# A mixture-of-experts kernel: first expert layer with the weight's blocks as the stationary operand

## The edit

The first expert layer takes a 128 x 128 block of w1 as the stationary operand and the 128 tokens of the tile as the moving one, so that its result has the hidden features on the partitions already. VectorE's copy and the eight transposes of the result are gone, and relu reads the four banks of the product (two tiles of them by turns), one tile earlier than before. Since weights whose place is known only at run time are now read from one of two fixed buffers (`w1_cur`), SyncE loads the tile's w1, 1 MB, for each tile in two halves of 512 KB, as soon as the tile two before has used that half; the load of all of w1 ahead of the loop is gone. `hT` has two buffers. On SyncE the stores and loads of the long convolution's strips come after the last of these loads in program order.

```diff
--- before.py
+++ after.py
@@ -116,8 +116,7 @@
         Xf = X[:, :, :].rearrange("p i d -> p (i d)")
         xg = [carve(Xf, at, D) for _ in range(2)]
         xgT = [carve(Xf, at, KT, P) for _ in range(2)]
-        h_raw = carve(Xf, at, H)
-        hT = carve(Xf, at, HT, P)
+        hT = [carve(Xf, at, HT, P) for _ in range(2)]
         y_out = [carve(Xf, at, D) for _ in range(2)]
         B2 = carve(Xf, at, E * D)
 
@@ -222,6 +221,7 @@
         psum = [ctx.enter_context(nc.psum_tensor(f"bank{k}", [P, 2, 512], F32)) for k in range(4)]
 
 
+        w1_cur = [W1[:, k * KT * H:(k + 1) * KT * H].rearrange("p (k n) -> p k n", k=KT) for k in range(2)]
         Xr = W1[:, 0:NT * D]
         flip = W2[:, E * HT * D - P:]
 
@@ -240,8 +240,8 @@
 
 
 
-        ACT_CREDITS = ("hT_ready",)
-        PE_CREDITS = ("y_done", "down_done")
+        ACT_CREDITS = ("hT_ready", "hT_ready")
+        PE_CREDITS = ("y_done", "y_done", "down_done")
         DVE_CREDITS = ("y_biased", "conv_read0", "conv_read1", "k_step")
 
         @block.sync
@@ -271,9 +271,6 @@
             sp.wait_ge(s("rows_zero"), 1)
             sp.dma_start(x1_rows[DUMMY:DUMMY + P, :], zero_rows).then_inc(s("x1_stored"), 16)
             sp.dma_start(x2_rows[DUMMY:DUMMY + P, :], zero_rows).then_inc(s("x1_stored"), 16)
-            for e in range(E):
-                sp.dma_start(W1[:, e * KT * H:(e + 1) * KT * H].rearrange("p (k n) -> p k n", k=KT),
-                             w1[e].rearrange("(k p) n -> p k n", p=P)).then_inc(s("w1_in"), 16)
             sp.wait_ge(s("abc_ready"), 3)
             for e in range(E):
                 sp.dma_start(W2[:, e * HT * D:(e + 1) * HT * D].rearrange("p (k n) -> p k n", k=HT),
@@ -287,6 +284,23 @@
             sp.wait_ge(s("x1_stored"), 16 * (2 + 2 * (NT // 4)))
             sp.wait_ge(s("x1_transposed"), NT // 4)
             sp.dma_start(B2, b2.rearrange("(a e) n -> a (e n)", a=1).broadcast_to([P, E * D])).then_inc(s("b2_in"), 16)
+
+            def expert_up(t, k, first=False):
+                e = sp.value_load(tile_expert[0:1, bass.ds(t, 1)], min_val=0, max_val=E - 1)
+                rows = w1[bass.ds(e, 1)].rearrange("a (k p) n -> p (a k) n", p=P)
+                for hb in range(2):
+                    if not first:
+                        sp.wait_ge(s("h_done"), 2 * t + (hb - 3))
+                    sp.dma_start(w1_cur[k][:, :, 512 * hb:512 * hb + 512],
+                                 rows[:, :, 512 * hb:512 * hb + 512]).then_inc(s(f"w1_in{k}{hb}"), 16)
+
+            sp.wait_ge(s("experts_ready"), 1)
+            for t in range(2):
+                expert_up(t, t, first=True)
+            with sp.Fori(2, SLOT_TILES - 2, 2) as t2:
+                for k in range(2):
+                    expert_up(t2 + k, k)
+            expert_up(SLOT_TILES - 1, 0)
 
             sp.wait_ge(s("k_step"), STEPS // LAG * K_TILES + 1)
             sp.dma_start(k_rows, kseq[:, 0:P + L]).then_inc(s("k_stored"), 16)
@@ -304,7 +318,7 @@
             for g in range(NT // 4):
                 sp.dma_start(X[:, 4 * g:4 * g + 4, :], x2_tiles[:, 4 * g:4 * g + 4, :]).then_inc(s(f"x2_in{g}"), 16)
 
-            sp.wait_ge(s("y_done"), SLOT_TILES + 1)
+            sp.wait_ge(s("y_done"), SLOT_TILES + 2)
             for m, w in enumerate((w_gate, w_up)):
                 sp.dma_start(wgu[m][:, 0:FT - 1, :], w[0:(FT - 1) * P, :].rearrange("(r p) n -> p r n", p=P)
                              ).then_inc(s("wq_in"), 16)
@@ -568,14 +582,14 @@
             def expert(t):
                 return act.value_load(tile_expert[0:1, bass.ds(t, 1)], min_val=0, max_val=E - 1)
 
-            def relu(t):
+            def relu(t, k):
                 e = expert(t)
                 act.wait_ge(s("y_done"), t + 1)
                 for hb in range(2):
-                    act.wait_ge(s("h_transposed"), 2 * t + hb + 1)
+                    act.wait_ge(s("h_done"), 2 * t + hb + 1)
                     for q in range(4 * hb, 4 * hb + 4):
-                        last = nc.scalar.activation(hT[:, q, :], bank(4 + hb)[:, P * (q % 4):P * (q % 4 + 1)], ACT.Relu,
-                                                    bias=b1T[:, bass.ds(e * HT + q, 1)])
+                        last = nc.scalar.activation(hT[k][:, q, :], bank(2 + 2 * k + hb)[:, P * (q % 4):P * (q % 4 + 1)],
+                                                    ACT.Relu, bias=b1T[:, bass.ds(e * HT + q, 1)])
                     last.then_inc(s("hT_ready"), 1)
 
             def x_cols(t, k):
@@ -592,12 +606,12 @@
             act.wait_ge(s("table_ready"), 1)
             x_cols(0, 0)
             x_cols(1, 1)
+            relu(0, 0)
             with act.Fori(0, SLOT_TILES - 2, 2) as t2:
                 for k in range(2):
-                    relu(t2 + k)
+                    relu(t2 + k + 1, 1 - k)
                     x_cols(t2 + k + 2, k)
                     scale(t2 + k, k)
-            relu(SLOT_TILES - 1)
             scale(SLOT_TILES - 1, 0)
 
 
@@ -815,29 +829,25 @@
                     last = nc.tensor.transpose(bank(0)[:, P * kt:P * kt + P], xg[k][:, P * kt:P * kt + P], ident[:, :])
                 last.then_inc(s("xg_used"), 1)
 
-            def h_cols(t):
-                for hb in range(2):
-                    pe.wait_ge(s("h_ready"), 2 * t + hb + 1)
-                    pe.wait_ge(s("hT_ready"), 2 * t + 1)
-                    for q in range(4):
-                        last = nc.tensor.transpose(bank(4 + hb)[:, P * q:P * q + P],
-                                                   h_raw[:, (4 * hb + q) * P:(4 * hb + q + 1) * P], ident[:, :])
-                    last.then_inc(s("h_transposed"), 1)
-
-            def up(t, k, e):
+            def up(t, k, loads, first=False):
                 pe.wait_ge(s("xgT_ready"), t + 1)
                 for hb in range(2):
-                    for kt in range(KT):
-                        last = nc.tensor.matmul(bank(2 + hb), xgT[k][:, kt, :],
-                                                W1[:, bass.ds(e * (KT * H) + (kt * H + hb * 512), 512)],
-                                                start=(kt == 0), stop=(kt == KT - 1))
+                    pe.wait_ge(s(f"w1_in{k}{hb}"), loads)
+                    if not first:
+                        pe.wait_ge(s("hT_ready"), 2 * t + hb - 1)
+                    for q in range(4):
+                        for kt in range(KT):
+                            last = nc.tensor.matmul(bank(2 + 2 * k + hb)[:, P * q:P * q + P],
+                                                    w1_cur[k][:, kt, (4 * hb + q) * P:(4 * hb + q + 1) * P],
+                                                    xgT[k][:, kt, :], start=(kt == 0), stop=(kt == KT - 1))
                     last.then_inc(s("h_done"), 1)
 
-            def down(t, e):
-                pe.wait_ge(s("hT_ready"), 2 * t + 3)
+            def down(t, k, e):
                 pe.wait_ge(s("y_biased"), t + 1)
                 for q in range(HT):
-                    last = nc.tensor.matmul(bank(6)[:, 0:D], hT[:, q, :], W2[:, bass.ds(e * (HT * D) + q * D, D)],
+                    if q % 4 == 0:
+                        pe.wait_ge(s("hT_ready"), 2 * t + 3 + q // 4)
+                    last = nc.tensor.matmul(bank(6)[:, 0:D], hT[k][:, q, :], W2[:, bass.ds(e * (HT * D) + q * D, D)],
                                             start=(q == 0), stop=(q == HT - 1))
                 last.then_inc(s("y_done"), 1)
 
@@ -845,27 +855,23 @@
                 return pe.value_load(tile_expert[0:1, bass.ds(t, 1)], min_val=0, max_val=E - 1)
 
             pe.wait_ge(s("table_ready"), 1)
-            pe.wait_ge(s("w1_in"), 16 * E)
-            e0 = pe.value_load(tile_expert[0:1, 0:1], min_val=0, max_val=E - 1)
             x_rows(0, 0, 1)
             pe.wait_ge(s("xgT_ready"), 1)
             x_rows(1, 1, 1)
-            up(0, 0, e0)
+            up(0, 0, 16, first=True)
             pe.wait_ge(s("w2_in"), 16 * E)
             with pe.Fori(0, SLOT_TILES - 2, 2) as t2:
                 for k in range(2):
                     t = t2 + k
-                    h_cols(t)
-                    up(t + 1, 1 - k, expert(t + 1))
+                    up(t + 1, 1 - k, t2 * 8 + 16 * (k + 1))
 
                     pe.wait_ge(s(f"gathered{k}"), t2 * 8 + 32)
                     pe.wait_ge(s("xgT_ready"), t + 2)
                     for kt in range(KT):
                         last = nc.tensor.transpose(bank(0)[:, P * kt:P * kt + P], xg[k][:, P * kt:P * kt + P], ident[:, :])
                     last.then_inc(s("xg_used"), 1)
-                    down(t, expert(t))
-            h_cols(SLOT_TILES - 1)
-            down(SLOT_TILES - 1, expert(SLOT_TILES - 1))
+                    down(t, k, expert(t))
+            down(SLOT_TILES - 1, 0, expert(SLOT_TILES - 1))
 
 
             pe.wait_ge(s("flip_ready"), 1)
@@ -1181,7 +1187,7 @@
             for e in range(1, E - 1):
                 link(V.scalar_tensor_tensor(out=r_tx[:, e % 2, :], in0=iota[:, 0:TAB], scalar=r_e[:, 1, e:e + 1],
```

(11 more changed lines are left out.)

## The program it belongs to

```python
x = _layernorm(x + _L0_attn_ref(x, ...))   # depthwise conv + selective scan
x = _layernorm(x + _L0_ffn_ref(x, ...))    # the experts, below
x = _layernorm(x + _L1_attn_ref(x, ...))   # long convolution over the sequence
x = _layernorm(x + _L1_ffn_ref(x, ...))    # fp4-quantized gated MLP

def _L0_ffn_ref(x, gate_w, gate_b, w1, b1, w2, b2):    # w1 [8, 256, 1024], w2 [8, 1024, 256]
    logits = x_flat @ gate_w.T + gate_b
    probs = jax.nn.softmax(logits * ROUTE_SCALE, axis=-1)
    topk_vals, topk_idx = jax.lax.top_k(probs, TOPK)   # TOPK = 2
    ...
    h = jax.nn.relu(jnp.einsum('nd,edh->neh', x_flat, w1) + b1)
    y = jnp.einsum('neh,eho->neo', h, w2) + b2
    out_flat = jnp.einsum('ne,neo->no', dense_gate, y)
```

## Baseline

| | before |
|---|---|
| time, median of 3 runs | 1242.5 us |
| profiled execution, span | 1241.4 us |
| PE busy | 1124.0 us (91%), 5205 instructions |
| PE weight loads busy | 811.2 us (65%), 5206 instructions |
| VectorE busy | 777.5 us (63%) |
| ScalarE busy | 387.7 us (31%) |
| GpSimd busy | 501.6 us (40%) |
| moved by DMA | 94.56 MB, mean 76 GB/s |
| chain that ended last | PE 83%, DVE 9% |

### Its profile

The page is one execution under the profiler, slowest core; times in us unless marked ns, Lnnn a source line. Parts: engine busy times, 40 slices in busy tenths (PEclk is TensorE's granted clock), DMA queues, the critical chain, the costliest instruction groups (busy, mean ns, idle before and its releaser), DMA issues.

```text
span 1241.4 us, 24863 instructions
## 1 busy us (share of the span) xinstructions
PE 1124.0 (91%) x5205; PEld 811.2 (65%) x5206; DVE 777.5 (63%) x3988; ACT 387.7 (31%) x1051; POOL 501.6 (40%) x677
## 2 busy tenths in 40 slices
PE   4759397999999999999999899499996999999996
PEld 4744254666677766666776566279994666766764
DVE  6776793555555555555555454545556889999984
ACT  3336002333333333333333233310003233333332
POOL 1012182333333333333333233300003788888873
PEclk7658698999999999999999899699998999999998
DMA  8377100221222122211222523768830000000000
GB/s 297 128 248 265 64 0 22 34 34 30 33 34 32 31 34 34 34 31 32 34 30 43 161 34 68 226 220 285 274 118 0 5 17 17 13 17 14 16 17 22
DMA packets 58962, 94.56 MB, mean 76 GB/s; under 512 B 6348, under 2 KB 45912, under 8 KB 58808
## 3 DMA queue, kind: packets, MB, share of 16 engines
q1 hardware_dynamic: 45208, 75.38, 18.3%
q0 software_dynamic: 13728, 18.88, 9.4%
HBM read 71.80 MB, written 22.45 MB: 76 GB/s over the span
## 4 chain that ended last, share of the span: by engine, by line
PE 83%; DVE 9%; issue 2%; DMA 2%; ACT 2%; POOL 1%; SPq 0%; DVEq 0%; ACTq 0%; POOLq 0%
PE bank L840 20%; PE bank L831 19%; PE bank L943 12%; PE bank L894 10%; PE bank L969 7%; PE bank L823 5%; PE bank L955 2%; DVE W L1047 2%; PE bank L864 1%; PE bank L755 1%; PE bank L720 1%; DVE stats L1110 1%; DMA x_rows<-X,scatter_ids 1%; PE bank L808 1%; PE bank L776 1%
## 5 line engine op out<-in xcount | busy, mean ns | idle before, releaser
L840 PE MATMUL bank<-W,X 128*128 x1136 | 262.5, 385 | 3.6 <-ACT X L577 3.0
L831 PE MATMUL bank<-W,X 128*128 x568 | 257.1, 595 | 0.3 <-issue 0.3
L840 PEld LDWEIGHTS bank<-W,X 128*128 128x128 f32 x1136 | 213.9, 193 | 31.9 <-issue 4.7
L1211 DVE SCALAR_TENSOR_TENSOR kprod<-kseq,a_lag 64x64 f32<-64x64 f32 x1120 | 178.3, 213 | 9.7 <-issue 9.7
L1219 DVE COPY X<-bank 128x512 f32<-128x512 f32 x142 | 98.2, 692 | 126.9 <-PE bank L831 126.9
L831 PEld LDWEIGHTS bank<-W,X 128*128 128x128 f32 x568 | 103.1, 192 | 103.3 <-issue 103.3
L577 ACT ACTIVATE X<-bank,b1T 128x128 f32<-128x128 f32 x568 | 154.5, 383 | 36.8 <-issue 31.7
L943 PE MATMUL bank<-W 128*128 128x352 f32 x512 | 159.8, 466 | 0.9 <-ACT W L629 0.9
L393 POOL DMA_INDIRECT x_rows<-X,scatter_ids x71 | 113.7, 1601 | 60.0 <-POOL scatter_ids L390 60.0
L943 PEld LDWEIGHTS bank<-W 128*128 128x128 f32 x512 | 96.4, 193 | 50.3 <-issue 2.4
L1224 DVE TENSOR_TENSOR X<-bank,X 128x256 f32<-128x256 f32 x71 | 30.2, 425 | 155.9 <-PE bank L840 155.9
(11 more groups left out here) (219 smaller groups left out, 1484.3 us busy)
## 6 DMA issues: line engine op xcount, KB each, us to landing
W<-in_L_ffn_w SPq DMA_DIRECT2D x16, 1024.0 KB, 11.9
R<-k_rows SPq DMA_DIRECT2D x32, 512.0 KB, 6.4
W<-k_rows SPq DMA_DIRECT2D x32, 512.0 KB, 5.9
x_rows<-X SPq DMA_DIRECT2D x16, 512.0 KB, 4.2
X<-in_L_attn_x SPq DMA_DIRECT2D x8, 512.0 KB, 6.7
X<-x_rows SPq DMA_DIRECT2D x8, 512.0 KB, 7.4
out<-X SPq DMA_DIRECT2D x32, 128.0 KB, 1.7
X<-x_rows,gather_ids POOLq DMA_INDIRECT x73, 2.8
```

Of the source, the lines that this page charges most:

```text
L831: last = nc.tensor.matmul(bank(2 + hb), xgT[k][:, kt, :], W1[:, bass.ds(e * (KT * H) + (kt * H + hb * 512), 512)], start=(kt == 0), stop=( ...
L840: last = nc.tensor.matmul(bank(6)[:, 0:D], hT[:, q, :], W2[:, bass.ds(e * (HT * D) + q * D, D)], start=(q == 0), stop=(q == HT - 1))
L1211: last = V.scalar_tensor_tensor(out=kprod[:, u, :], in0=kseq[:, bass.ds(t * STEPS + (P + lo), KD)], scalar=1.0, in1=a_lag[:, u, 1:], op0=A ...
```

## A guess before measuring

GpSimd's cycle of at least 7.35 us plus landing delay was to replace TensorE as the limit: likeliest period about 7.95 us, a gain of 71 x 0.06 = 4 us, so 1238 us, range 1200 to 1288.

## Measured

The kernel now needs 14.6% more time.

The changed kernel takes 1423.6 us (median of 4 runs, 1420.09 to 1428.89) against 1242.4 us, a ratio of 1.146 with a 95% interval of 1.143 to 1.150: 181 us slower. The forecast was 1238 us, at most 1288 us.

The account below looks back on a forecast made before the run.

Parts of the forecast that it names:

- TensorE's own work: Expert loop: 32 short records at 3.6 to 4.1 us replace 4.3 to 4.6 us; TensorE alone needs 7.2 to 7.6 us per tile.
- The delay of a landing: Expert loop: w1 loads on the same DMA engines delay each landing by 0.3 to 1.3 us.
- GpSimd's serial cycle as the new limit: Expert loop: scatter, landing and gather take at least 7.35 us per tile and take back nearly all of TensorE's gain.
- The strongest way to the other side: Expert loop: scatters wait behind both load halves, landing 1.3 us longer, period 8.65 us, kernel 1288 us; slower given chance 0.39.
- The rest: Loads of w1, with over 10 us each, should arrive in time; the front loses no wait by the missing w1 load.

## Afterwards

### Why the prediction was wrong, point by point

**The main cause.** The change loads 1 MB of w1 per tile on the same DMA engines that carry the scatter and the gather of the rows. In the kernel before, the scatter landed 3.8 us after its issue, and in the changed kernel 5.9 us. GpSimd issues the next gather only after that landing, so the delay goes straight into the pace of the loop: a tile went from 8.0 to 10.5 us. Three runs show it. The changed kernel without the loads, which works with the weights of its first two tiles throughout, took 1221.5 us instead of 1423.6 us. With all loads kept and only the gather issued before the wait for the landing, it took 1189.0 us, although the scatter still landed after 6.1 us. The kernel before with the loads alone added took 1368.8 us instead of 1242.4 us, in one run. So the loads hurt through the wait between scatter and gather, not by their bandwidth, and not by weights that came late.

**TensorE's own work, predicted at 7.2 to 7.6 us per tile: right.** Where TensorE had no wait for the gather, a tile took 7.24 us: 32 records of the first layer 3.57 us, 16 of the second 3.46 us, the row transposes 0.22 us. The prediction read the cost of a record of 128 columns from the long convolution's stretch, 116 ns at clock 0.95; it measured 112 ns at full clock. Its own bounds, 3.6 to 4.1 us in place of 4.3 to 4.6 us, add up to 7.0 to 7.8 us per tile and not 7.2 to 7.6 us, which changes nothing here. With the gather issued first the kernel was 53 us faster than before, and 71 x (8.0 - 7.24) is 54 us.

**The delay of a landing, estimated at 0.3 to 1.3 us: this is the term that was mis-sized.** It measured 1.8 us in the changed kernel as GpSimd's mean wait (4.4 against 2.6 us), 2.2 us where the loads were added to the kernel before (4.8 us), and 2.1 us from issue to landing. By the prediction's own sum, GpSimd's cycle of 7.35 us plus the delay, 1.8 to 2.1 us would have given 9.15 to 9.45 us per tile and 1324 to 1345 us for the kernel: about half of the loss. The estimate came from a burst of loads in the kernel before, between 600 and 700 us, that cost TensorE 4.9 us, and the prediction does not say how 4.9 us over 100 us became 0.3 to 1.3 us per landing. The wait of that one landing stands in the same trace (SPq is SyncE's DMA queue; rows from several engines, put in order of time):

```profile
683.03 3.99 SPq L297 DMA_DIRECT2D R<-k_rows  x8
...
684.18 1.60 POOL L393 DMA_INDIRECT x_rows<-X,scatter_ids  x1 [0.84 <-POOL scatter_ids L390]
...
693.35 0.18 POOL L381 COPY gather_ids<-table_id 128x1 int32 x1 [7.57 <-DMA x_rows<-X,scatter_ids]
...
698.31 0.69 PE L864 MATMUL bank<-ident,X 128*128 128x128 f32 x2 [4.32 <-DMA X<-x_rows,gather_ids]
...
699.28 5.93 PE L840 MATMUL bank<-W,X 128*128 x16 [0.28 <-issue]
```

Beside eight loads of 512 KB GpSimd waited 7.57 us for the landing instead of 2.6 us, TensorE idled 4.32 us for the gather, and the second layer took 5.93 us instead of 3.62 us. This is 4 MB at once and not 1 MB per tile, so it does not give the size, but the whole course of the loss could be seen in it: landing, gather, idle time, slow matmuls. The Trainium skill, page "DMA: Bandwidth & Descriptors", section "Queues, rings and completion order", says that each DMA engine goes round its queues one packet at a time and drains a whole packet before it switches. That fits a scatter that lands late while the engines are only 45% busy, the share in the changed kernel from 400 to 600 us; no run here looked at single packets.

**GpSimd's serial cycle as the new limit, read at 7.35 us: the size was right, but it was not the longest path.** Without the loads GpSimd's own cycle was 7.3 us, but a tile took 7.7 us. A ring through two tiles, which was not in the sum, set the pace. Behind the landing also stand the gather, the transposes, the second layer, the bias, the gate and the next scatter, and one turn of it serves two tiles. Without the loads a turn took 15.5 us, at full clock: more than TensorE's own 14.5 us for two tiles and only about 0.5 us under the 16.0 us of before. By this reckoning it was too short to show in the kernel before, and it alone would have taken back more than half of the gain even on quiet DMA engines: 21 us faster, not 53. In the changed kernel a turn took 21.3 us. Of what was added, 3.4 us are the landings (5.9 instead of 3.8 us for the scatter, 4.1 instead of 2.8 us for the gather) and about 3 us are slower matmuls (second layer 6.5 against 3.7 us, transposes 0.7 against 0.4 us). This split is worked out from single turns, so it does not add up to the tenth.

**The clock was not in the sum either.** The prediction took durations at full clock. Once TensorE idled 4.25 us for a gather, the 16 records of the second layer took 6.47 us instead of 3.62 us, and they are part of the ring that made TensorE idle: the loss feeds itself. With eight dummy matmuls per tile to fill the idle time the clock held at 0.99 and the kernel was 64 us faster, at 1360.1 us, with more work done. At least a third of the 181 us is thus the clock, by one run; the dummies take 1.8 us of TensorE per tile themselves. How large the clock's share is beyond that stays open.

**The strongest way to the other side was the right mechanism, and too mild.** The prediction named it: each scatter waits behind both halves of a load, the landing takes 1.3 us longer, a tile 8.65 us and the kernel 1288 us. It stopped at the landing; the measured delay, the gather's own delay in the ring and the clock make 2.5 us per tile.

**The rest held.** TensorE never waited for w1. Without the load of all of w1 the loop began at 195.9 us instead of 195.6 us, so that load had cost nothing. The loads of the long convolution's strips, moved behind the loop's last tiles, show no cost either: from the last second layer to the end the kernel takes 1 us more.

### What to carry to other kernels

Before putting traffic beside a latency-bound DMA, look for who waits for its landing and what stands behind that wait: here a landing 2.1 us later, with the gather and the clock that followed from it, cost 181 us, and a gather issued ahead of the wait made the late landing free. When the leading engine gets shorter, add up each ring that goes round through other engines over one tile and over two, with the landings at their loaded length, since a chain that shows no wait may have almost no slack. If the sum then leaves TensorE idle for some microseconds at a time, cost the work behind the idle time at the lower clock. A burst in the old trace may already show all of this once.

### What the runs showed of the hardware

An f32 block of 128 x 128 weights with 128 columns moving passes in 112 ns per record (3.57 us for 32). The records of 512 columns of the kernel before passed in 430 ns each (3.44 us for eight), a quarter of which is 108 ns, so four times as many weight loads cost 4 ns per record of 128 columns. An accumulating scatter of 128 rows of 1 KB went from 3.8 to 6.1 us under 1 MB of loads per tile, while the DMA engines were 45 to 67% busy. At 121 GB/s (the change) and at 178 GB/s (gather issued first) it landed almost equally late, 5.9 and 6.1 us.
